# Expert weights loaded once per expert, and token gathers four tiles ahead, in a fused vision-tower and mixture-of-experts kernel

## What was changed

W1 and W2 are loaded once per expert, in the order of the experts. W1 now has one buffer, loaded in three pieces of 256 hidden columns; each piece is issued when the last tile of the expert before has used that piece. W2 has two buffers, by the expert's parity. The table holds, beside each tile's owner, the number of tiles up to the end of each expert, and SyncE waits for those counts with no branch and no loop. TensorE reads a tile's owner from the table in the middle of `up` (for `down` of the same turn) and in the middle of `down` (for `up` of the next), waits by it, and addresses W2 by its parity. ScalarE reads the owner too: the bias of W1 is now Gelu's per-partition bias, so Gelu runs in six pieces of 128x128, where it ran in two (128x512 and 128x256). Lists and gathers run four tiles ahead, with four gather buffers, and the list and the transposed rows of one turn go to different PSUM banks. The first half of the picks is read back once the tiles of the first 24 experts are stored.

```diff
-RING = 4
+RING = 8
+AHEAD = 4
 STEP = 8
 TABLE = TILES + RING
+PIECES = 3
+PIECE_W = HIDDEN // PIECES
+ENDS = TABLE + 1
...
-        ew1_even, ew2_even = sb("ew1_even", [DC + 1, KC, HIDDEN]), sb("ew2_even", [128, MC, DIM])
+        ew1_sb, ew2_sb = sb("ew1_sb", [DC, KC, HIDDEN]), sb("ew2_sb", [128, 2, MC * DIM])
+        b1_t = sb("b1_t", [128, 2, DC])
...
+            sp.dma_start(b1_rows[:], eb1.rearrange("g e (m p) -> (g e m) p", p=128).rearrange("(a r) p -> r a p", r=DC)).then_inc(ld_b1, 16)
             ew1_v = ew1.rearrange("g e (k p) m -> (g e) p k m", p=DC)
...
             ew2_v = ew2.rearrange("g e (k p) n -> (g e) p k n", p=128)
-            sp.dma_start(ew1_sb[0][0:DC], ew1_v[0]).then_inc(ew1_ready[0], 16)
-            sp.dma_start(ew1_sb[0][DC:DC + 1, KC - 1, :], eb1_v[0:1]).then_inc(ew1_ready[0], 16)
-            sp.dma_start(ew2_sb[0][:], ew2_v[0]).then_inc(ew2_ready[0], 16)
+            def load_w1(e, piece):
+                cols = slice(piece * PIECE_W, (piece + 1) * PIECE_W)
+                sp.dma_start(ew1_sb[:, :, cols], ew1_v[e][:, :, cols]).then_inc(ew1_ready[piece], 16)
+            def load_w2(e):
+                sp.dma_start(ew2_sb[:, e % 2].rearrange("p (k n) -> p k n", n=DIM), ew2_v[e]).then_inc(ew2_ready, 16)
+            sp.sem_inc(mm1_done, MC)
+            for piece in range(PIECES):
+                load_w1(0, piece)
+            load_w2(0)
+            sp.wait_ge(ew2_ready, 16)
+            load_w2(1)
...
-            def load_w1(tile, u, *wait):
-                e = sp.value_load(table[0:1, bass.ds(tile, 1)], min_val=0, max_val=ALL_E - 1)
-                if wait:
-                    sp.wait_ge(*wait)
-                sp.dma_start(ew1_sb[u][0:DC], ew1_v[bass.ds(e, 1)].rearrange("a p k m -> p (a k) m")).then_inc(ew1_ready[u], 16)
-                sp.dma_start(ew1_sb[u][DC:DC + 1, KC - 1, :], eb1_v[bass.ds(e, 1), :]).then_inc(ew1_ready[u], 16)
-            def load_w2(tile, u, *wait):
-                e = sp.value_load(table[0:1, bass.ds(tile, 1)], min_val=0, max_val=ALL_E - 1)
-                if wait:
-                    sp.wait_ge(*wait)
-                sp.dma_start(ew2_sb[u][:], ew2_v[bass.ds(e, 1)].rearrange("a p k n -> p (a k) n")).then_inc(ew2_ready[u], 16)
...
             sp.wait_ge(table_ready, 1)
-            load_w1(1, 1)
-            load_w2(1, 1)
-            sp.wait_ge(mm1_done, 2)
-            load_w1(2, 0)
...
-            with sp.Fori(0, TILES // STEP) as q:
-                with ExitStack() as reached:
-                    for pair in range(STEP // 2):
-                        reached.enter_context(sp.If(q * STEP + 2 * pair < n))
-                        start = q * STEP + 2 * pair
-                        with sp.If(start == last_pair):
-                            for u in range(2):
-                                sp.wait_ge(o_free[u], q * (8 * STEP) + 16 * pair)
-                            for j in (2 * pair, 2 * pair + 1):
...
-                        with sp.If(start < last_pair):
-                            for j in (2 * pair, 2 * pair + 1):
-                                t = q * STEP + j
-                                load_w1(t + 3, ring_pos(j, 3, 2), mm1_done, t * 2 + 4)
-                                load_w2(t + 2, ring_pos(j, 2, 2), mm2_done, t + 1)
-            sp.wait_ge(ew1_ready[0], after_even)
-            sp.wait_ge(ew1_ready[1], after_others)
+            for e in range(1, ALL_E):
+                before = sp.value_load(table[0:1, ENDS + e - 1:ENDS + e], min_val=1, max_val=TILES)
+                for piece in range(PIECES):
+                    sp.wait_ge(mm1_done, before * MC + (piece + 1) * (MC // PIECES))
+                    load_w1(e, piece)
+                if e >= 2:
+                    earlier = sp.value_load(table[0:1, ENDS + e - 2:ENDS + e - 1], min_val=1, max_val=TILES)
+                    sp.wait_ge(mm2_done, earlier)
+                    sp.wait_ge(ew2_ready, 16 * e)
+                    load_w2(e)
+            lower = sp.value_load(table[0:1, ENDS + ALL_E - EXPERTS - 1:ENDS + ALL_E - EXPERTS], min_val=1, max_val=TILES)
+            n = sp.value_load(table[0:1, TABLE:TABLE + 1], min_val=1, max_val=TILES)
...
+            sp.wait_ge(o_free[0], lower_even)
+            sp.wait_ge(o_free[1], lower_odd)
+            for g in range(NC):
+                load_picks(g, 0)
             for u in range(2):
-                sp.wait_ge(ew2_ready[u], after_ew2)
-                sp.wait_ge(o_free[u], after_ew2)
...
+                pe.wait_ge(ld_b1, 16)
+                for a in range(2):
+                    last = pe.transpose(ps[:, a, KC * DIM:KC * DIM + DC], b1_rows[:, a], ident[0:DC, 0:DC])
...
             def make_list(tile_no, u):
                 pe.wait_ge(place_ready, tile_no + 1)
                 for b in range(NC):
-                    last = mm(ps[:, 4 + u, 0:LIST_W], place[:, u, b], list_col[:, u, b], b == 0, b == NC - 1)
+                    last = mm(ps[:, 5 - u, 0:LIST_W], place[:, u, b], list_col[:, u, b], b == 0, b == NC - 1)
                 last.then_inc(list_done, 1)
-            def turn(u):
+            def turn(u, w):
                 for k in range(KC):
-                    last = pe.transpose(ps[0:DC, 4 + u, k * SLOTS:(k + 1) * SLOTS], xg[:, u, k * DC:(k + 1) * DC], ident)
+                    last = pe.transpose(ps[0:DC, 4 + u, k * SLOTS:(k + 1) * SLOTS], xg[:, w, k * DC:(k + 1) * DC], ident)
                 last.then_inc(xt_done, 1)
-            def up(u, ms=range(MC)):
+            def up(u, arrived, ms=range(MC), between=None):
                 for m in ms:
-                    o = ps[:, 2 * u + m // 4, (m % 4) * SLOTS:(m % 4 + 1) * SLOTS]
-                    mm(o, ew1_sb[u][0:DC, 0, m * 128:(m + 1) * 128], xt[0:DC, u, 0], True, False)
-                    last = mm(o, ew1_sb[u][:, 1, m * 128:(m + 1) * 128], xt[:, u, 1], False, True)
-                    if m in (3, MC - 1):
-                        last.then_inc(mm1_done, 1)
-            def down(u):
+                    if between is not None and m == MC // 2:
+                        between()
+                    if m % (MC // PIECES) == 0:
+                        pe.wait_ge(ew1_ready[m // (MC // PIECES)], arrived)
+                    o = ps[:, 2 * u + m // 3, (m % 3) * SLOTS:(m % 3 + 1) * SLOTS]
+                    for k in range(KC):
+                        last = mm(o, ew1_sb[:, k, m * 128:(m + 1) * 128], xt[:, u, k], k == 0, k == KC - 1)
+                    last.then_inc(mm1_done, 1)
+            def owner_of(tile):
+                return pe.value_load(table[0:1, bass.ds(tile, 1)], min_val=0, max_val=ALL_E - 1)
+            def down(t, u, buffer, between):
                 for m in range(MC):
-                    last = mm(ps[:, 6 + u, 0:DIM], ht[:, u, m], ew2_sb[u][:, m], m == 0, m == MC - 1)
+                    if m == MC // 2:
+                        between()
+                    if m % (MC // 2) == 0:
+                        pe.wait_ge(ht_ready, t * MC + m + MC // 2)
+                    last = mm(ps[:, 6 + u, 0:DIM], ht[:, u, m], ew2_sb[:, bass.ds(buffer, 1), m * DIM:(m + 1) * DIM].rearrange("p a n -> p (a n)"),
+                              m == 0, m == MC - 1)
                 last.then_inc(mm2_done, 1)
...
             mm(ps[0:1, 2, 0:TABLE], owner[:], ident[0:TABLE, 0:TABLE]).then_inc(owner_done, 1)
             pe.wait_ge(xg_ready[0], 16)
-            turn(0)
+            turn(0, 0)
             pe.wait_ge(xt_ready, 1)
-            pe.wait_ge(ew1_ready[0], 32)
-            up(0, range(4))
+            up(0, 16, range(4))
             make_list(0, 0)
             pe.wait_ge(fetch_ready, 1)
             make_list(1, 1)
-            up(0, range(4, MC))
+            up(0, 16, range(4, MC))
             pe.wait_ge(list_read, 1)
             make_list(2, 0)
             pe.wait_ge(fetch_ready, 2)
+            make_list(3, 1)
+            pe.wait_ge(fetch_ready, 3)
             pe.wait_ge(xg_ready[1], 16)
-            turn(1)
+            turn(1, 1)
             n = pe.value_load(table[0:1, TABLE:TABLE + 1], min_val=0, max_val=TILES)
             with pe.Fori(0, TILES // STEP) as q:
                 with ExitStack() as reached:
+                    owners = [None, None]
+                    def look(which, tile):
+                        owners[which] = owner_of(tile)
+                    look(1, q * STEP + 1)
                     for pair in range(STEP // 2):
                         reached.enter_context(pe.If(q * STEP + 2 * pair < n))
                         for j in (2 * pair, 2 * pair + 1):
                             t = q * STEP + j
                             pe.wait_ge(xt_ready, t + 2)
-                            u = ring_pos(j, 1, 2)
-                            pe.wait_ge(ew1_ready[u], q * (16 * STEP) + 32 * ((j + 1) // 2 + 1))
-                            up(u)
-                            make_list(t + 3, ring_pos(j, 3, 2))
-                            pe.wait_ge(fetch_ready, t + 3)
```

(125 more changed lines are left out.)

51 lines of the change are left out of this document (15 added, 36 removed).

## The computation

```python
combine = gw[:, :, None] * ew            # zero for experts that a token did not pick
y = jnp.zeros_like(xf)                   # xf: 784 x 192
for g in range(G):                       # G = 4 groups, E = 8 experts each
    h = jax.nn.gelu(jnp.einsum('nd,edm->enm', xf, W1[g]) + b1[g][:, None, :], approximate=False)
    o = jnp.einsum('enm,emd->end', h, W2[g]) + b2[g][:, None, :]
    y = y + jnp.einsum('end,ne->nd', o, combine[:, g, :])
```

## The kernel as it stood

| what | value |
|---|---|
| median of 3 runs (663.51 to 675.31) | 675.16 us |
| the profiled execution, its own time | 669.49 us |
| its span | 667.7 us |
| PE busy | 562.4 us (84%) |
| DVE busy | 384.6 us (58%) |
| ACT busy | 188.9 us (28%) |
| POOL busy | 186.1 us (28%) |
| mean granted TensorE clock | 0.939 |
| moved by DMA | 104.51 MB, mean 157 GB/s |

### Its profile

How to read it: one execution, slowest core, us unless ns; L and a number is a source line. 1 busy time by engine, 2 the same in 40 slices (tenths; PEclk the granted TensorE clock), 3 DMA queues, 4 the chain that set the end, 5 groups by cost and what they waited for, 6 DMA issues and landing times.

```text
span 667.7 us, 13819 instructions
## 1 busy us (share of the span) xinstructions
PE 562.4 (84%) x4094; PEld 501.2 (75%) x4094; DVE 384.6 (58%) x1168; ACT 188.9 (28%) x420; POOL 186.1 (28%) x203
## 2 busy tenths in 40 slices
PE   4789999797876269989898999989988999899783
PEld 3576586454545159989898999989988998899783
DVE  2565244688886965555555556545555556466417
ACT  0402222658765102222122222222212222122200
POOL 1060002330522212323233333323323233333302
PEclk9999999999997558989899999989989899899977
DMA  9900000000000137878888889979878798789961
GB/s 182 237 16 1 0 1 1 0 1 9 7 5 18 27 107 194 244 210 238 239 230 239 248 251 257 250 197 247 242 221 250 191 259 255 217 245 249 243 196 39
DMA packets 86337, 104.51 MB, mean 157 GB/s; under 512 B 7148, under 2 KB 70341, under 8 KB 86312
## 3 DMA queue, kind: packets, MB, share of 16 engines
q1 hardware_dynamic: 78498, 89.81, 49.2%
q0 software_dynamic: 6576, 13.48, 7.6%
q10 hardware_dynamic: 1238, 0.91, 0.8%
HBM read 96.49 MB, written 7.69 MB: 156 GB/s over the span
## 4 chain that ended last, share of the span: by engine, by line
PE 45%; DMA 25%; DVE 16%; issue 8%; ACT 4%; SPq 1%; DVEq 0%; POOLq 0%
PE ps L442 41%; DMA xg<-xn_dram,fetch 22%; ACT vu_t L915 2%; PE ps L753 2%; DVE vu_t L1270 2%; DMA pixels<-in_x_dram 1%; DMA picks<-picks_dram 1%; DVE total L1543 1%; DVE e_sb L1286 1%; DVE e_max L1284 1%; DVE e_sb L1259 1%; DVE list_sb L1478 1%; SPq L333 1%; DVE e_max L1257 1%; DVE fetch_f L1483 1%
## 5 line engine op out<-in xcount | busy, mean ns | idle before, releaser
L1059 POOL DMA_INDIRECT xg<-xn_dram,fetch x69 | 66.6, 965 | 156.4 <-DVE fetch L1485 118.8
L442 PE MATMUL ps<-xt,ew_even 96*128 96x128 f32 (+1 forms) x816 | 100.6, 280 | 1.5 <-DVE xt L1432 1.5
L442 PEld LDWEIGHTS ps<-xt,ew_even 96*128 96x128 f32 (+1 forms) x816 | 99.4, 197 | 1.9 <-DVE xt L1432 1.9
L1096 POOL DMA_INDIRECT picks_dram<-o_sb,store x66 | 65.7, 995 | 123.4 <-ACT o_sb L985 123.4
L442 PE MATMUL ps<-xt,ew_odd 96*128 96x128 f32 (+1 forms) x792 | 98.0, 281 | 1.0 <-DVE xt L1432 1.0
L442 PEld LDWEIGHTS ps<-xt,ew_odd 96*128 96x128 f32 (+1 forms) x792 | 97.0, 198 | 1.4 <-issue 1.4
L1472 DVE TENSOR_TENSOR place<-slot_rel,cst 98x1024 bf16<-98x1024 f32 x69 | 84.5, 1225 | 2.4
L985 ACT ACTIVATE o_sb<-ps,gate 128x192 f32<-128x192 f32 x66 | 27.8, 421 | 185.4 <-PE ps L442 179.9
L442 PE MATMUL ps<-ew_odd,ht 128*128 128x192 f32 x396 | 75.6, 344 | 0.0
L442 PE MATMUL ps<-ew_even,ht 128*128 128x192 f32 x396 | 75.1, 343 | 0.0
L967 ACT ACTIVATE ht<-ps 128x512 f32<-128x512 f32 x67 | 40.0, 597 | 107.9 <-PE ps L442 106.6
(11 more groups left out here) (227 smaller groups left out, 728.3 us busy)
## 6 DMA issues: line engine op xcount, KB each, us to landing
ew_even<-in_L_ffn_W_dram SPq DMA_DIRECT2D x67, 576.0 KB
ew_odd<-in_L_ffn_W_dram SPq DMA_DIRECT2D x66, 576.0 KB
picks<-picks_dram SPq DMA_DIRECT2D x16, 294.0 KB
pixels<-in_x_dram SPq DMA_DIRECT2D x21, 112.0 KB, 9.4
w_sb<-in_L_tok_w_dram SPq DMA_DIRECT2D x3, 576.0 KB, 13.5
xg<-xn_dram,fetch POOLq DMA_INDIRECT x69
picks_dram<-o_sb,store POOLq DMA_INDIRECT x66
xn_dram<-hn SPq DMA_DIRECT2D x8, 73.5 KB
```

What stands on the lines that cost most here:

```text
L442: return pe.matmul(o, lhs, rhs, start=start, stop=stop)
L1059: pool.indirect_dma_start(xg[:, u], None, xn_dram, bass.IndirectOffsetOnAxis(fetch[:, u:u + 1], 0)).then_inc(xg_ready[u], 16)
L1096: pool.indirect_dma_start(picks_dram, bass.IndirectOffsetOnAxis(store[:, r:r + 1], 0), o_sb[:, u], None).then_inc(o_free[u], 16)
```

## Timing with the edit

Change in run time: -3.2%.

| what | before | after |
|---|---|---|
| median | 670.27 us (4 runs, 663.51 to 675.31) | 647.25 us (4 runs, 642.24 to 652.78) |
| the profiled execution, its own time | 669.49 us | 642.24 us |
| its span | 667.7 us | 640.4 us |
| PE busy | 562.4 us | 551.7 us |
| mean granted TensorE clock | 0.939 | 0.944 |

The ratio after to before is 0.968, with a 95% interval of 0.958 to 0.977: the kernel is faster by about 3%.

The account below looks back on a forecast made before the run. TensorE sets the pace in the expert loop, interrupted by 35.0 us of waits for gathered rows. From about 672 us: 672 - 33 (waits) + 4 (lists) + 4 (W1 refill) + 4 (table reads) = 651 us, range 634 to 676 us.

Parts of the forecast that it names:

- the lead time of the gathers: Expert loop: a gather issued less than one turn before need makes TensorE wait, 35.0 us over the page with shared DMA.
- The new lead: Expert loop: a gather is issued about two turns (10 us) before its turn.
- Nearly all gather waits go, minus 33 us: Expert loop: nearly all of TensorE's 35.0 us of waits for gathered rows go, minus 33 us.
- The weight traffic is a second cause of the waits, and its halving helps: Expert loop: gathers share DMA engines with 133 weight loads, 78 MB; the change cuts them to 64, about 38 MB.
- The refill of the single W1 buffer mostly fits, plus 4 us: At 31 expert changes W1 is refilled while TensorE works; a piece has about 4 us, mostly fits: plus 4 us.
- TensorE's reads of the table are mostly covered, plus 4 us: Two table reads a turn on TensorE: already issued matmuls should cover most of their time, plus 4 us.
- The rival, reads that aren't covered and cost 63 us: TensorE's 131 reads at 0.48 us uncovered, 63 us, time near 710 us; slower by over 2% had chance 0.13.
- Two more lists, plus 4 us: Before the first full turn: two more lists, about 2 us of VectorE each, plus 4 us.
- Gelu in six pieces fits within a turn: ScalarE in the loop: Gelu in six pieces fits within a turn; no time added.
- The tail stays: Behind the loop: the tail stays as it is, since the picks' second half still waits for the last tile.
- The starting point of 672 us: Whole kernel: the time the terms start from, about 672 us, said to lie between profiled time and median.

## Afterwards

### Why the prediction was right, and where it missed

The forecast was 651 us (634 to 676), faster; the kernel took 647.25 us, against 670.27 us. The number holds, and so does the main mechanism, the lead time of the gathers; of the smaller terms some were missed.

The main cause is the lead time of the gathers, and nothing else in the change. With only lists and gathers moved four tiles ahead, and all weights loaded as before, the kernel took 646.5 us, ratio 0.952 (0.941 to 0.964), which is as good as the whole change. With the whole change and only the gathers put back to their old moment it took 678.0 us, longer than the kernel before, although lists, buffers and banks stayed as changed. The reason can be read from the landings. Before, a gather was issued some 3.5 us before its transposes were due (in one turn issued at 366.44 us, due at about 370.0, begun at 371.38). Gathers land in 2.5 to 5.1 us (median 4.3) in the changed kernel, and in 2.6 to 5.2 us (median 3.3) with late gathers and halved traffic: either way a part of them comes after 3.5 us, and none after the 8.6 us that they have now. With early gathers and all the weight loads of before they took up to 7.8 us (median 6.9), and that too is less than their lead, 8.5 us or more there. The new lead was put at about two turns, 10 us; it is 8.6 us, and that was enough.

- **Nearly all gather waits go, minus 33 us: right.** They went from 35.0 to 3.8 us, and the loop from 391.5 to 358.8 us. The two numbers agree by luck in part: 31.2 us of waits went, 9.5 us of new waits for W1 came, and the matmuls got 10.7 us shorter (562.4 to 551.7 us busy), a term that the sum did not have. Most of it is `down`, 150.7 us before and 143.1 after. Six times before the change a wait of 1.5 us or more was followed by a `down` of 3.05 to 3.79 us, not 2.12, at a granted clock of 0.55 to 0.69; but behind one of 1.84 us `down` took 2.18 us at a clock of 1.00, so that the length of the wait alone does not say when the clock falls. The longest wait, 3.10 us, was followed by a `down` of 3.53 us. TensorE's timeline there, and then the busy times by stretch (each engine's busy us and instructions, the granted clock, the DMA share and GB/s), show a clock of 1.00 ahead of that wait and 0.58 behind it, for the most part the lower of its two levels (1.2 and 2.4 GHz):

```profile
633.59 0.63 PE L753 MATMUL ps<-cst,xg 128*96 128x128 f32 x2 [3.10 <-DMA xg<-xn_dram,fetch]
634.01 3.53 PE L442 MATMUL ps<-ew_odd,ht 128*128 128x192 f32 x12
```

```profile
630.00:633.50 3.50, 0.49 (x11) 0.38 (x9) 1.20 (x7) 0.43 (x2) 0.96 (x1) 1.00 0.99 236
633.60:637.50 3.90, 3.90 (x14) 3.64 (x14) 2.53 (x7) 0.00 (x0) 0.00 (x0) 0.58 0.88 246
```

- **The weight traffic is a second cause of the waits, and its halving helps: wrong for the outcome.** Traffic does move the size of the waits while the gathers are late: 24.2 us of them with 64 MB moved in all, 30.1 us with an extra 576 KB a turn. But it does not decide whether there are any, and with early gathers it brings none back: with the same extra 576 KB a turn, 104 MB in all, TensorE waited 0.7 us for rows from 240 us on. What the halved traffic pays for is the change's own single W1 buffer: with the extra 576 KB a turn, the waits for W1 rose from 9.5 to 38.6 us and the time to 704.8 us. Loading once per expert has no measured worth on its own, since the kernel that loads for every tile but gathers early took 646.5 us. That kernel moves about 250 GB/s through the loop, and its four runs spread from 630 to 660 us, while those of the changed kernel lie between 642 and 653 us. The mean granted clock does not explain the spread, 0.949 in the shortest run and 0.948 in the longest; whether the traffic makes it stays open. So does what loading once per expert would do with late gathers and without reads on TensorE.

- **The refill of the single W1 buffer mostly fits, plus 4 us: too small.** It was 9.5 us in seven waits, and the longest one was followed by an `up` of 4.34 us at a granted clock of 0.68. The 4 us between a piece's release and its use was right, and over the whole kernel a piece landed in 3.1 us (median), which fits; what the step left out is experts with one tile following each other, where a piece is issued right behind W2's 576 KB and took 6.4 us (median, 488 to 500 us) to land.

- **TensorE's reads of the table are mostly covered, plus 4 us: no cost could be measured.** A turn is 5.07 us with two reads and was 5.08 us with none, and with the reads moved right ahead of `up` and `down` the kernel took 646.2 us, with 0.3 us more in about one turn of eight. But they are covered only as long as TensorE does not wait. With the gathers put back late, some 21 turns waited for rows, and `down` behind such a wait took 2.47 us and not 2.12; ahead of the weight loads for `down` stood 14.7 us of gaps in which TensorE waited for nothing that the profile shows, against 0.6 us in the changed kernel and 1.3 us of idle time of any kind in the kernel before. Such gaps stand also where the rows landed just in time and no wait is named (`down` of 2.48 us at 336.49 us). With every read made twice they grew to 35.3 us, and the time by 22.6 us. These gaps, some 13 us more than in the kernel before, outweigh the 11 us by which the gather waits are shorter (24.2 us against 35.0), and go far to explain why the change with late gathers is slower than the kernel before; that they are its whole reason is not shown, as no kernel with late gathers and without the reads was run. The rival, reads that aren't covered and cost 63 us, would have come true in part had the gathers stayed late. By the Trainium skill ("TensorE: Matmul & The Clock Gate", section "Architectural detail: the array is 16× 32×32, not 1× 128×128"), TensorE's queue holds 64 instructions. The runs agree with a lead of that kind: the reads don't show after unbroken work, and do show after a wait; the depth itself isn't measured here.

- **Two more lists, plus 4 us: near.** The stretch from the first transposes to the first full turn grew by 2.9 us (15.2 to 18.1). The front ahead of it ended 2.4 us later in the profile, which nothing in the sum spoke of, and no run looked into it.

- **Gelu in six pieces fits within a turn: right.** It is busy 118.5 us for 402 pieces, 1.8 us a turn, and with 0.42 us for the scaling by the gate that is well under 5.07 us.

- **The tail stays: right,** 28.6 and 28.7 us.

- The starting point of 672 us was between the profiled time and the first median; over all runs the kernel before is at 668 to 670 us, which takes up 2 to 4 us of the difference between 651 and 647.

### What to carry to other kernels

Compare the time from a load's issue to its landing with the time from its issue to its use, turn by turn, before you blame bandwidth: here one more turn of lead removed the waits at full traffic, while halved traffic without it left two thirds of them. When a transfer is made smaller and its buffer is made single at the same time, price the refill in the worst sequence (here one-tile experts in a row) and not on average. A register read on TensorE was free here as long as the engine had issued work ahead; put it where nothing has just been waited for, or a part of its price comes on top of every wait.

### What the runs showed of the hardware

- Two table reads a turn in the middle of `up` and `down` cost TensorE nothing while it does not wait (5.07 us a turn with them, 5.08 without). Right ahead of `up` and `down` they cost 0.3 us in about one turn of eight. Behind a wait, every read made twice opened gaps of mostly 0.62 to 0.68 us in the middle of `down`. On VectorE idle time stands behind such a read in every turn, 0.46 us in the changed kernel (31.8 us in 69 gaps).
- A 576 KB load a turn, issued by ScalarE into unrelated buffers, raised the landing time of SyncE's 192 KB pieces from 3.1 to 5.2 us and that of the gathers from 4.4 to 5.2 us (medians, 300 to 580 us). With late gathers and no extra loads the gathers' median was 3.3 us, and with early gathers and all the weight loads of before it was 6.9 us (whole kernel).
- The sum of TensorE's named waits understates what they cost: late gathers had 20 us more of them than the changed kernel and took 31 us longer. What is named leaves out the reads that a wait uncovers (`down` of 2.47 us at a granted clock of 1.00) and the clock that falls behind some waits (`down` of 3.53 us).
